# Summing placed edges one group later in a four-layer graph network

**Trace summary.** How to read it: one execution, slowest core, us unless ns; L and a number is a source line. 1 busy time by engine, 2 the same in 40 slices (tenths; PEclk the granted TensorE clock), 3 DMA queues, 4 the chain that set the end, 5 groups by cost and what they waited for, 6 DMA issues and landing times.

```text
span 7888.4 us, 193299 instructions
## 1 busy us (share of the span) xinstructions
PE 6376.9 (81%) x51960; PEld 5605.0 (71%) x51961; DVE 3734.2 (47%) x10295; ACT 2322.9 (29%) x6289; POOL 5573.8 (71%) x5731
## 2 busy tenths in 40 slices
PE   6777788888775777777769999999999677777777
PEld 4777788888764555555559999999999555555555
DVE  5567666666655444444443333333333333333333
ACT  2111111111123444444432222222222344444433
POOL 3777777777754777777747777777777177777776
PEclk8555555555556777777765555555555567777776
DMA  2222222222211111111112222222222011111111
GB/s 67 63 64 60 62 60 59 59 60 59 61 54 35 41 41 41 40 41 41 41 34 40 40 39 40 39 39 39 40 39 39 22 40 41 41 41 41 41 41 44
DMA packets 459601, 360.14 MB, mean 46 GB/s; under 512 B 356514, under 2 KB 364969, under 8 KB 457417
## 3 DMA queue, kind: packets, MB, share of 16 engines
q0 software_dynamic: 183104, 282.04, 15.0%
q1 hardware_dynamic: 275945, 70.81, 4.4%
HBM read 340.25 MB, written 39.31 MB: 48 GB/s over the span
## 4 chain that ended last, share of the span: by engine, by line
PE 29%; DMA 18%; issue 17%; POOL 17%; DVE 10%; ACT 4%; ACTq 3%; DVEq 3%; POOLq 0%; SPq 0%
POOL gat L461 17%; DMA gat<-rows,idx 13%; PE ps L640 6%; PE ps L783 5%; DMA gat<-kv_rows,idx 5%; PE ps L591 4%; PE ps L606 4%; PE ps L755 3%; ACT acc L503 3%; PE ps L1271 3%; ACTq L491 2%; PE ps L409 2%; DVE acc L559 1%; DVEq L559 1%; DVE stage L1639 1%
## 5 line engine op out<-in xcount | busy, mean ns | idle before, releaser
L461 POOL DMA_INDIRECT gat<-rows,idx x4080 | 3922.8, 961 | 1632.4 <-issue 1078.1
L461 POOL DMA_INDIRECT gat<-kv_rows,idx x1616 | 1622.5, 1004 | 572.3 <-issue 478.2
L783 PEld LDWEIGHTS ps<-qy,oht 128*128 128x128 f32 x6464 | 1518.9, 331 | 79.5 <-issue 3.4
L755 PE MATMUL ps<-msg,oh 128*128 128x69 f32 (+1 forms) x6480 | 1504.3, 412 | 4.8 <-DVE msg L1545 2.7
L783 PE MATMUL ps<-qy,oht 128*128 x6464 | 1480.4, 410 | 1.8 <-ACT oht L1115 0.9
L755 PEld LDWEIGHTS ps<-msg,oh 128*128 128x128 f32 x6480 | 1471.2, 332 | 5.9 <-DVE msg L1545 2.9
L640 PE MATMUL ps<-acc 128*128 128x256 bf16 x3360 | 1048.8, 403 | 312.6 <-ACT acc L503 195.0
L503 ACT CAST acc<-ps 128x512 bf16<-128x512 f32 x1680 | 979.0, 583 | 1066.6 <-PE ps L640 1066.1
L591 PE MATMUL ps<-gat,oh 128*128 128x64 bf16 x7392 | 460.8, 224 | 567.8 <-DMA gat<-rows,idx 288.7
L688 DVE TENSOR_TENSOR acc<-acc 128x512 bf16<-128x512 bf16 x840 | 357.4, 426 | 1111.1 <-DMA gat<-rows,idx 945.0
L591 PEld LDWEIGHTS ps<-gat,oh 128*128 128x128 bf16 x7392 | 375.8, 125 | 659.0 <-issue 656.5
(11 more groups left out here) (365 smaller groups left out, 5898.6 us busy)
## 6 DMA issues: line engine op xcount, KB each, us to landing
gat<-rows,idx POOLq DMA_INDIRECT x4080
att<-attr_s SPq DMA_DIRECT2D x1620, 16.0 KB
gat<-kv_rows,idx POOLq DMA_INDIRECT x1616, 2.5
attr_s<-in_edge_attr SPq DMA_DIRECT2D x100, 250.0 KB
kv_rows<-stage SPq DMA_DIRECT2D x1, 1792.0 KB, 8.1
kv_rows<-stage SPq DMA_DIRECT2D x1, 1344.0 KB, 6.2
rows<-acc SPq DMA_DIRECT2D x1, 1344.0 KB, 6.3
rows<-qy SPq DMA_DIRECT2D x1, 1344.0 KB, 6.3
```

What stands on the lines that cost most here:

```text
L461: nc.gpsimd.indirect_dma_start(to[:, k, u, 0:width], None, table, bass.IndirectOffsetOnAxis(ap=idx[:, k, u:u + 1], axis=0)).then_inc(s["la ...
L755: mm = nc.tensor.matmul(ps[:, 4 + k % 2, u * width:(u + 1) * width], oh[:, k, u, :], rhs(u), start=True, stop=True)
L783: mm = nc.tensor.matmul(ps[:, 2 + b, u * D:(u + 1) * D], oht[:, b, u, :], qf[:, bass.ds(places[u] * D, D)], start=first is None, stop=True ...
```

**Old kernel.**

- Time, median of three: 7880.6 us
- Profiled execution, its own time: 7890.17 us
- Its span in the trace: 7888.4 us
- TensorE matmul busy: 6376.9 us (81%)
- TensorE weight load busy: 5605.0 us (71%)
- VectorE busy: 3734.2 us (47%)
- ScalarE busy: 2322.9 us (29%)
- GpSimd busy: 5573.8 us (71%)
- Mean granted TensorE clock: 0.608
- Placement matmuls, L1271: 889.1 to 1982.7 us

**Computes.**

```python
edge_index = jnp.stack([src, dst])
h = relu(layernorm(x))
# attention layer
score = sum(k[src] * q[dst], axis=-1)                      # 4 heads of 16
score = exp(clip(score / 8, -5, 5))
wv = segment_sum(v[src] * score[..., None], dst)
z = segment_sum(score, dst)
x = x + residual_and_layernorm((wv / (z + 1)) @ Wo + bo + h @ Wf + bf)
# graph convolution, over the edges and the loops of the nodes
h = relu(layernorm(x))
x = x + relu(segment_sum((h @ W)[src] * norm, dst) + b)
...
x = x + segment_sum(h[src], dst) * in_deg ** -0.5
```

**Change tried.** TensorE's side of a placement is issued at the end of groups 1 and 3 of a round, where it was issued at the end of groups 0 and 2. The buffer (k // 2), the semaphore values and VectorE's marking stay as they are.

```diff
             def place_edges(w, i, k):
-                if k % 2 == 0:
+                if k % 2 == 1:
                     b = k // 2
                     pe.wait_ge(s_place, (i - PLACE[w][0]) * 2 + (w * (WCOLS // CPB) + b + 1))
                     for c in range(CPB):
```

**Estimate beforehand.** The prediction took TensorE with its stall and GpSimd's gathers as nearly level bounds, the gathers being the floor. Winning 43 of 47 us idle time gave 7880.6 - 43 = 7838 us, range 7824 to 7862.

**Effect.** The edit saved 1.0% of the run time.

The changed kernel took 7798.3 us (median of four, 7794.0 to 7800.5) against 7879.5 us for the kernel before on the same chip: ratio 0.9896, 95% interval 0.9878 to 0.9913, so 1.04% faster. That is 81 us, about twice the 43 us that were forecast and outside the range. The profiles are of single executions: the one of the kernel before took 7890.2 us, one of its slower (7867.4 to 7893.9 us), so the spans differ by more than the medians.

A forecast was written before the change was run, and what follows sets the result against it.

The forecast's parts named there:

- the stall as the bound, and its removal: Marking rounds: TensorE's wait for L1639, about 1.4 us a pair, goes away, leaving TensorE needing 9.5 us a pair.
- The forecast's 10.94 us a pair: Marking rounds before the change: 100 placements over 1093 us, giving the time of one pair of groups.
- the wait that could move to the transposes: Transposes reading VectorE's edge one-hot: part of the stall could move there, but it was estimated to just fit.
- the idle time of GpSimd: Marking rounds: only the gathers' idle time, 47 us, can be won; 43 us of it was taken.
- the borders between stages: First pairs and segment borders keep some of the 47 us idle time, so only 43 us is taken.
- the size of the floor: Marking rounds: GpSimd's gathers with 0.30 us of issue each cost 10.48 us a pair, above TensorE's 9.5.
- The strongest way to the other side: Marking rounds: one more gather a pair under VectorE's f16 one-hots adds 0.5 us, ending about 7885 us; slower chance 0.03.

**Why the kernel got faster by twice the forecast.**

**The main cause.** In the marking rounds of the attention layer TensorE waited at the end of every second group for VectorE's last product of the marking, about 1.4 us, and with its work that made 11.03 us for a pair of groups. With the placement a group later the wait is gone, and the pace passes to GpSimd's gathers: eight of them to a pair, each 0.961 us and 0.30 us of issue behind it, 8 x 1.261 = 10.09 us, and 10.10 us is what a pair takes. 0.93 us over 99 pairs is 92 us, and the profiled span fell by 91.1 us; the medians, from 7879.5 to 7798.3 us, fell by 81 us, as the profiled execution of the kernel before was one of its slower. Seen from the gathers, the 92 us are 43 us less idle time in the marking rounds, 40 us of shorter gathers and 9 us less idle time at the border behind them.

**Right: the stall as the bound, and its removal.** The forecast had TensorE's wait as what sets the pace, and the gathers as the floor behind it. The wait was gone after the change. With seven of the eight placement matmuls left out on top of it the kernel took 7796.3 us, no measurable difference: TensorE no longer set the pace. With the same seven left out and the wait kept, it took 7807.5 us: the wait had cost time only because wait and work together passed what the gathers need. The forecast's 10.94 us a pair divided by 100 where first to last placement spans 99 pairs, 11.03 us, which changes nothing in its sum. It also put the wait that could move to the transposes at nothing; TensorE does wait there, 1.1 us a pair (111.0 us), at no cost under the gathers' pace.

**Right: the idle time of GpSimd.** The forecast counted 47 us in which the gathers waited for nothing but the slower pace, and took 43 us of it. For the same number of gathers, 796, the idle time fell from 46.6 to 3.5 us, by 43 us. That the two figures meet so closely is in part luck: the forecast had the borders between stages as keeping some of the gain, and at the one behind the marking rounds GpSimd's longest idle time fell from 10.51 to 1.53 us, 9 us more of gain.

**Wrong: the size of the floor.** The forecast said that gathers cost 10.48 us a pair, from their mean of 1.011 us in the marking rounds of the kernel before, and so that only idle time can be won. This term was mis-sized: after the change they cost 10.10 us a pair, at a mean of 0.961 us, and that is the missing 40 us (804.57 less 764.73 us for 796 gathers). The mean was read in a stretch where TensorE set the pace, where the length of a gather was no floor but came out of the order in which GpSimd and VectorE met. The profile before had the better number beside it: from 200 to 400 us, where the gathers had no idle time, 157 of them took 152.38 us, 0.971 us each. With that, the floor is 8 x 1.271 = 10.17 us, and the forecast would have been 0.86 x 99 = 85 us from the true pitch of 11.03 us. That would have been near for the wrong reason in part: VectorE marks nothing from 200 to 400 us, and the same stretch after the change has 0.979 us a gather (152.76 us for 156).

**What makes a gather long.** A gather takes 0.94 us alone. One that starts while VectorE runs an instruction with both tensor inputs in SBUF is longer by what that instruction has left, less 0.12 us. Before the change 87 gathers began under the 992-element slot compare and ran 0.38 us over on average; after it 71 did, near the end of the compare, and ran 0.10 us over. All gathers' time above 0.94 us each was 56.9 us before and 15.9 us after. That the inputs' place is what counts is shown by two kernels that differ in one operand: a 1.81 us add in VectorE's idle time, once a pair, took the changed kernel to 7900.1 us (ratio to the kernel before 1.0043) with both inputs in SBUF, and left it at 7780.6 us (ratio 0.9892, the change's own being 0.9896) with one input in PSUM.

The Trainium skill, page SBUF — State Buffer, section SBUF: two separate sides, says that VectorE and GpSimd share a port pair as an exclusive lock, which a VectorE instruction with two SBUF inputs holds against a GpSimd operation that reads SBUF, for the whole instruction, if it starts first. By that rule the time of a gather, which takes its row numbers from an index tile in SBUF, depends on what VectorE runs at its start, and the trace agrees: 0.383 us over on average under the slot compare, 0.001 us over under instructions with an input in PSUM. The rule's other half, that a GpSimd operation which starts first holds VectorE for its whole time, is not what these rows show: the slot compare that began 0.66 us into a gather of 0.94 us kept its 0.67 us. Only where both began together was VectorE's instruction a little longer, by up to 0.06 us, and the gather as a rule not held (27 of 29 that began in the first 0.02 us of such an instruction after the change).

**The strongest way to the other side** in the forecast was that the shifted order puts more gathers under VectorE's one-hots. The mechanism was the one at work, with the other sign, and the forecast put it at nothing in its sum: once the gathers set the pace, VectorE's product starts as the rows land, and so most likely its one-hots fall at fixed places between the starts of gathers, here mostly with a gather starting at their very end. That this phase hangs on the lengths of VectorE's instructions, and so is luck rather than a property of the change, agrees with two more kernels: two extra compares a pair, about 0.68 us together, ahead of the marking or behind it, left the gathers in pace but with means of 0.976 and 0.977 us, and cost 0.23% in both places. Why both places cost the same was not isolated.

**Ruled out: TensorE's clock.** The granted clock rose from 0.50 to 0.58 in the marking rounds. In the changed kernel 50 us hold 40 gathers at 0.73 and at 0.50 alike, and with seven placement matmuls left out the clock stayed at 0.50 and the gathers' pace was the same (791 in 1000 us, against 790).

**What to carry to other kernels.**

When a stall is taken away, ask which engine sets the pace next, and take its time per item from a stretch where it already sets the pace, or from its shortest items, not from the stretch under the stall. Where GpSimd issues gathers back to back, look for VectorE instructions with both tensor inputs in SBUF at their starts: moving one by half a microsecond, or giving it an input in PSUM, changes the gathers' time, though no row names a wait for it. An instruction that hides in an engine's idle time can still cost, by what it holds.

**What the runs showed of the hardware.**

- The indirect gather took 0.94 us alone. Started under a VectorE tensor_tensor with both inputs in SBUF, it ended 0.82 us after that instruction, up to 2.60 us in all under the 1.81 us add; the profile shows this as a longer gather and not as a wait.
- The hold is the same for f16 compares and f32 compares or adds, and absent where VectorE read PSUM (L1774, L559), and for its tensor_reduce L1779 with one input (22 starts in the kernel before, none longer). VectorE's instruction keeps its length when it begins well into a gather: the 1.81 us add that began 0.38 us into a gather took 1.81 us.
- Which of the two is held turns on a few hundredths of a microsecond. In the marking rounds of the eight profiles, 146 gathers began up to 0.02 us after the start of such an instruction, and 6 of them were held; 134 began 0.04 to 0.06 us after it, and 133 were. In the first case VectorE's instruction is the longer one, the 0.67 us compare up to 0.73 us and the 1.81 us add up to 1.86 us, as in the kernel with the add (both inputs in SBUF):

```profile
1320.94 1.86 DVE L1773 TENSOR_TENSOR stage<-zeros 128x1600 f32<-128x1600 f32 x1
1320.95 0.95 POOL L462 DMA_INDIRECT gat<-kv_rows,idx  x1 [0.30 <-issue]
```

- TensorE's granted clock in the marking rounds was 0.50 before the change, with a wait of about 1.4 us in each pair, and 0.58 after it, up to 0.73 in a stretch of 50 us, with a wait of 1.1 us. With seven of eight placement matmuls left out of the changed kernel it stayed at 0.50, although TensorE worked less (79% busy, against 89%) and waited longer (2.0 us a pair). No run settles what raised it.
